# Gram blocks of a cross network in three float32r passes instead of one float32 product

**Profiler page.** The page is one execution under the profiler, slowest core; times in us unless marked ns, Lnnn a source line. Parts: engine busy times, 40 slices in busy tenths (PEclk is TensorE's granted clock), DMA queues, the critical chain, the costliest instruction groups (busy, mean ns, idle before and its releaser), DMA issues.

```text
span 1313.5 us, 19924 instructions
## 1 busy us (share of the span) xinstructions
PE 1270.3 (97%) x5616; PEld 973.4 (74%) x5616; DVE 1039.5 (79%) x3248; ACT 752.9 (57%) x2572; POOL 988.3 (75%) x708
## 2 busy tenths in 40 slices
PE   2898999999999999999999999999999999999998
PEld 2566777877777777777778877787777877777777
DVE  3798988678886888778887788868898678886783
ACT  1455666466654666556665566655666466654672
POOL 6889888768886788858886788867888768853563
PEclk9898999999999999999999999999999999999999
DMA  5543332123222432223222242222222134222000
GB/s 178 117 99 82 94 96 64 53 50 70 62 56 57 45 73 61 63 48 64 60 63 56 48 70 64 64 45 56 63 63 63 53 51 68 62 54 55 2 1 1
DMA packets 182084, 81.91 MB, mean 62 GB/s; under 512 B 139740, under 2 KB 151005, under 8 KB 181975
## 3 DMA queue, kind: packets, MB, share of 16 engines
q1 hardware_dynamic: 103518, 70.80, 21.4%
q10 hardware_dynamic: 68216, 7.29, 3.9%
q0 software_dynamic: 10240, 2.58, 2.8%
HBM read 74.12 MB, written 6.49 MB: 61 GB/s over the span
## 4 chain that ended last, share of the span: by engine, by line
PE 84%; DVE 10%; issue 3%; DMA 1%; POOL 1%; ACT 0%; SPq 0%; ACTq 0%; POOLq 0%; DVEq 0%
PE ps_ring L437 57%; PE ps_l L413 14%; DVE acc L758 8%; PE ps_mlp L457 5%; PE ps_ring L446 4%; PE ps_mlp L473 2%; PE ps_mlp L482 1%; DVE x1l L730 1%; POOL emb L359 1%; DVE sum_next L735 1%; DVE pairs L724 1%; PE ps_mlp L522 1%; DMA pairs<-x_dram 1%; DMA x_dram<-emb 0%; DMA emb<-in_table,rows_of 0%
## 5 line engine op out<-in xcount | busy, mean ns | idle before, releaser
L758 DVE SCALAR_TENSOR_TENSOR acc<-ps_ring,x0t,acc 128x128 f32<-128x128 f32 x2816 | 769.5, 343 | 184.2 <-PE ps_ring L437 184.1
L379 POOL TENSOR_TENSOR prod<-prod,later 128x1024 f32<-128x1024 f32 x192 | 460.1, 2396 | 226.2 <-ACT later L612 224.3
L437 PE MATMUL ps_ring<-wh,x1h 128*128 128x512 f32 (+1 forms) x1280 | 599.5, 468 | 13.4 <-DVE acc L758 10.7
L612 ACT ACTIVATE later<-ps_ring,x0t 128x128 f32<-128x128 f32 x1536 | 417.0, 383 | 333.4 <-PE ps_ring L437 321.7
L437 PE MATMUL ps_ring<-wl,x1h 128*128 128x512 f32 (+1 forms) x1280 | 500.1, 391 | 0.0
L437 PE MATMUL ps_ring<-wh,x1l 128*128 128x512 f32 (+1 forms) x1280 | 499.3, 390 | 0.0
L359 POOL DMA_INDIRECT emb<-in_table,rows_of x320 | 328.5, 1027 | 66.9 <-issue 39.0
L437 PEld LDWEIGHTS ps_ring<-wh,x1h 128*128 128x128 f32 x1280 | 242.3, 189 | 104.7 <-issue 36.0
L437 PEld LDWEIGHTS ps_ring<-wl,x1h 128*128 128x128 f32 x1280 | 242.7, 190 | 77.5 <-issue 34.7
L437 PEld LDWEIGHTS ps_ring<-wh,x1l 128*128 128x128 f32 x1280 | 241.5, 189 | 52.1
L413 PE MATMUL ps_l<-pairs,ws 117*128 117x512 f32 x448 | 229.6, 595 | 0.7 <-DVE pairs L724 0.7
(11 more groups left out here) (46 smaller groups left out, 362.3 us busy)
## 6 DMA issues: line engine op xcount, KB each, us to landing
pairs<-x_dram SPq DMA_DIRECT2D x221, 234.0 KB
same<-x_dram SPq DMA_DIRECT2D x32, 234.0 KB
emb<-in_table,rows_of POOLq DMA_INDIRECT x320
xt_dram<-spread ACTq DMA_DIRECT2D x32, 80.0 KB
x0t<-xt_dram SPq DMA_DIRECT2D x32, 80.0 KB, 3.1
gram<-in_w SPq DMA_DIRECT2D x3, 832.0 KB, 7.9
w<-in_w SPq DMA_DIRECT2D x13, 192.0 KB, 3.2
x_dram<-emb ACTq DMA_DIRECT2D x32, 72.0 KB, 2.6
```

Of the source, the lines that this page charges most:

```text
L379: nc.gpsimd.tensor_tensor(part, part, later[:, later_at(q, a), :, :], ALU.add).then_inc(s_fold, 1)
L437: mm = nc.tensor.matmul(out, x[:, g % 2, P * s:P * s + P], w[:, cols], start=(m == 0), stop=(m == 2))
L612: ins = nc.scalar.mul(to[:, i, P * n:P * n + P], ring("y", j, i)[:, P * n:P * n + P], x0t[:, g % 3, f % 4, 2 * h + i, f // 4:f // 4 + 1])
L758: nc.vector.scalar_tensor_tensor(to, src, x0, to, ALU.mult, ALU.add).then_inc(s_acc, 1)
```

**Starting point.**

- time, median of 3: 1314.68 us (1312.2 to 1315.1)
- profiled execution: 1315.27 us, span 1313.5 us
- granted TensorE clock, mean: 0.995
- TensorE busy: 1270.3 us, 97%
- TensorE weight loads: 973.4 us, 74%
- VectorE busy: 1039.5 us, 79%
- ScalarE busy: 752.9 us, 57%
- GpSimd busy: 988.3 us, 75%
- chain that ended last: TensorE 84%, VectorE 10%; L437 57%, L413 14%, L758 8%, L446 4%

**Reference program.**

```python
B, F, D = 1024, 39, 16
x0 = jnp.stack([tbl_f[ids[:, f]] for f in range(39)], axis=1)     # (1024, 39, 16)
xk, outs = x0, []
for W in (f0, f1, f2):            # (39*39, 128), (128*39, 128), (128*39, 128)
    z = jnp.einsum('bfd,bgd->bfgd', x0, xk).reshape(B, -1, D)
    xk = jnp.einsum('bpd,pm->bmd', z, W)
    outs.append(xk)
z = jnp.sum(jnp.concatenate(outs, axis=1), axis=-1)               # (1024, 384)
h = jnp.concatenate([z, dense_ctx], axis=1)                       # (1024, 400)
h = jnp.maximum(h @ W_top1 + b_top1, 0.0)
h = jnp.maximum(h @ W_top2 + b_top2, 0.0)
y = h @ W_top3
```

**Patch.** The Gram block is no longer one float32 matmul. x2 and the diagonal are each split in a high part of type float32r and a low part, the residue, and TensorE makes x2h x diagh, x2l x diagh and x2h x diagl in one accumulation. ScalarE copies x0 and x2 to float32r, VectorE subtracts to get the residues, and ScalarE makes two diagonals where it made one: its operations still go two by two, in eight slots instead of four. The slots in which the Gram blocks are made, and those of the layers on top, move to fit. In the diff only the new semaphores are left out.

```diff
@@ -50,7 +50,7 @@
 STORE_AT = 16
 SPREAD_AT = 12
 SECOND_STORE_AT = 9
-CTX_AT = 40
+CTX_AT = 45
 MULT_AT = (6, 8, 10, 12, 14, 16, 18)
 L1_AT = (0, 2, 4, 6, 8, 10, 12)
 HIGH_AT = 14
@@ -59,18 +59,22 @@
 FIRST_L1_AT = (5, 7, 8, 9, 11, 13, 14)
 FIRST_HIGH_AT = 16
 FIRST_LOW_AT = 17
-DIAG_AT = (3, 4, 6, 8)
+DIAG_AT = (3, 4, 6, 8, 11, 13, 14, 18)
+X0_HIGH_AT = 9
+X0_LOW_AT = 12
+X2_HIGH_AT = (16, 8)
+X2_LOW_AT = (19, 11)
 SUM1_AT = 70
-SUM2_AT = 15
-L3_AT = 15
+SUM2_AT = 18
+L3_AT = 18
 L3_STEP = 3
-SUM3_AT = 29
-H1_AT = (31, 32, 33, 34)
-RELU1_AT = 36
-H2_AT = (38, 39)
-RELU2_AT = 41
-Y_AT = 43
-OUT_AT = 45
+SUM3_AT = 32
+H1_AT = (34, 35, 36, 37)
+RELU1_AT = 39
+H2_AT = (41, 42)
+RELU2_AT = 44
+Y_AT = 46
+OUT_AT = 48
 
 
 def fields_of(k):
@@ -78,7 +82,7 @@
 
 
 def gram_at(c):
-    return (2, 5, 8, 11) if c == 0 else (7, 10, 13, 16)
+    return ((3, 6, 13, 15), (11, 13, 15, 17), (4, 7, 14, 17), (4, 7, 14, 17))[c]
 
 
 def l1_at(g):
@@ -173,7 +177,12 @@
         prod = sb("prod", [P, 2, 2, GF * P])
         later = sb("later", [P, LATER, 2, GF * P])
         x2t = sb("x2t", [P, 2, UNITS, P])
-        diag = sb("diag", [P, 2, UNITS, FC, UB])
+        x2h = sb("x2h", [P, 2, UNITS, P], F32R)
+        x2l = sb("x2l", [P, 2, UNITS, P], F32R)
+        x0h = sb("x0h", [P, 4, UNITS, GATHERS], F32R)
+        x0l = sb("x0l", [P, 2, 4, UNITS, GATHERS])
+        diagh = sb("diagh", [P, 2, UNITS, FC, UB], F32R)
+        diagl = sb("diagl", [P, 2, UNITS, FC, UB], F32R)
         gram = sb("gram", [P, FC, P])
 
         sum1_next = sb("sum1_next", [P, P])
@@ -439,13 +452,16 @@
                     mm.then_inc(s_y, 1)
 
             def gram_of(g, s):
-                pe.wait_ge(s_x2t, 2 * g + s // 2 + 1)
+                pe.wait_ge(s_x2h, 2 * g + s // 2 + 1)
+                pe.wait_ge(s_x2l, 2 * g + s // 2 + 1)
                 if s == 0:
                     pe.wait_ge(s_diag, g + 1)
                 emptied("gram", g, s)
-                nc.tensor.matmul(ring("gram", g, s)[:, 0:FC * UB], x2t[:, g % 2, s, :],
-                                 diag[:, g % 2, s, :, :].rearrange("p f b -> p (f b)"),
-                                 start=True, stop=True).then_inc(s_gram_ps, 1)
+                for m, (x, d) in enumerate(((x2h, diagh), (x2l, diagh), (x2h, diagl))):
+                    mm = nc.tensor.matmul(ring("gram", g, s)[:, 0:FC * UB], x[:, g % 2, s, :],
+                                          d[:, g % 2, s, :, :].rearrange("p f b -> p (f b)"),
+                                          start=(m == 0), stop=(m == 2))
+                mm.then_inc(s_gram_ps, 1)
 
             def tail(t, ut):
@@ -614,13 +630,27 @@
                                             x0t[:, g % 3, f % 4, 2 * h + i, f // 4:f // 4 + 1])
                     ins.then_inc(s_prod, 1)
 
+            def take_x0h(n):
+                act.wait_ge(*x0t_there(n))
+                wait(act, s_x0l, n)
+                nc.scalar.copy(x0h[:, :, :, :], x0t[:, n % 3, :, :, :]).then_inc(s_x0h, 1)
+
+            def take_x2h(g, h):
+                act.wait_ge(s_x2t, 2 * g + h + 1)
+                if h == 0:
+                    wait(act, s_gram_ps, UNITS * (g - 1))
+                nc.scalar.copy(x2h[:, g % 2, 2 * h:2 * h + 2, :], x2t[:, g % 2, 2 * h:2 * h + 2, :]
+                               ).then_inc(s_x2h, 1)
+
             def spread_fields(g, part):
                 if part == 0:
                     act.wait_ge(*x0t_there(g))
+                    act.wait_ge(s_x0l, g + 1)
                     wait(act, s_gram_ps, UNITS * (g - 1))
-                for b in (2 * part, 2 * part + 1):
-                    ins = nc.scalar.mul(diag[:, g % 2, :, :, b].rearrange("p s (j k) -> p j s k", j=4),
-                                        x0t[:, g % 3, :, :, :], mask[:, b:b + 1])
+                for to, src in ((diagh, x0t[:, g % 3, :, :, :]), (diagl, x0l[:, g % 2, :, :, :])):
+                    ins = nc.scalar.mul(
+                        to[:, g % 2, :, :, part].rearrange("p s (j k) -> p j s k", j=4),
+                        src, mask[:, part:part + 1])
                 if part == len(DIAG_AT) - 1:
                     ins.then_inc(s_diag, 1)
@@ -701,6 +731,14 @@
                         take_high(g + 1)
                     if g > 0 and u - 1 in gram_at(c):
                         take_gram(g - 1, gram_at(c).index(u - 1))
+                    if g == 0 and u == 1:
+                        take_x0h(0)
+                    if u == X0_HIGH_AT and g + 1 < ALL:
+                        take_x0h(g + 1)
+                    if u == X2_HIGH_AT[0]:
+                        take_x2h(g, 0)
+                    if u == X2_HIGH_AT[1] and g > 0:
+                        take_x2h(g - 1, 1)
                     if u in DIAG_AT:
                         spread_fields(g, DIAG_AT.index(u))
                     if t > 0:
@@ -709,8 +747,11 @@
                         act.wait_ge(s_zeros, 1)
                         wait(act, s_h1_ps, t)
                         act.dma_start(ctxt[0:CTX, :], t_ctx[t]).then_inc(s_ctx, LAND)
-            for s in range(UNITS):
-                take_gram(ALL - 1, s)
+            take_gram(ALL - 1, 0)
+            take_gram(ALL - 1, 1)
+            take_x2h(ALL - 1, 1)
+            take_gram(ALL - 1, 2)
+            take_gram(ALL - 1, 3)
             for ut in range(TSLOTS):
                 tail(TILES, ut)
             act.wait_ge(s_out, LAND * TILES)
@@ -735,6 +776,20 @@
                 nc.vector.tensor_reduce(sum1_next[:, CHUNK_B * c:CHUNK_B * c + CHUNK_B],
                                         ps_l1[:, :].rearrange("p (b i) -> p b i", i=DIM),
                                         AX_X, ALU.add).then_inc(s_sums, 1)
+
+            def take_x0l(n):
+                dve.wait_ge(s_x0h, n + 1)
+                wait(dve, s_diag, n - 1)
+                nc.vector.tensor_tensor(x0l[:, n % 2, :, :, :], x0t[:, n % 3, :, :, :],
+                                        x0h[:, :, :, :].bitcast(F32), ALU.subtract
+                                        ).then_inc(s_x0l, 1)
+
+            def take_x2l(g, h):
+                dve.wait_ge(s_x2h, 2 * g + h + 1)
+                place_of = slice(2 * h, 2 * h + 2)
+                nc.vector.tensor_tensor(x2l[:, g % 2, place_of, :], x2t[:, g % 2, place_of, :],
+                                        x2h[:, g % 2, place_of, :].bitcast(F32), ALU.subtract
+                                        ).then_inc(s_x2l, 1)
 
             def products(j):
                 q, k = place(j)
@@ -795,8 +850,17 @@
                         front(n, i)
                     if g + 1 < ALL and u == (LOW_AT if g else FIRST_LOW_AT):
                         take_low(g + 1)
+                    if g == 0 and u == 2:
+                        take_x0l(0)
+                    if u == X0_LOW_AT and g + 1 < ALL:
+                        take_x0l(g + 1)
+                    if u == X2_LOW_AT[0]:
+                        take_x2l(g, 0)
+                    if u == X2_LOW_AT[1] and g > 0:
+                        take_x2l(g - 1, 1)
                     if SLOTS * c + u == SUM1_AT:
                         move_sums(t)
+            take_x2l(ALL - 1, 1)
 
 
 def kernel(**inputs):
```

More of the change, by code:

```diff
@@ L226, in build @@
         s_x2t = sem("s_x2t")
+        s_x2h = sem("s_x2h")
+        s_x2l = sem("s_x2l")
+        s_x0h = sem("s_x0h")
+        s_x0l = sem("s_x0l")
         s_diag = sem("s_diag")
```

**After the run.** The kernel needs nearly the same time, 0.29% less.

The kernel after the change took 1310.86 us (1308.53 to 1312.34), before it 1314.69 us (1312.2 to 1316.86), 14 runs each: ratio 0.9971, 95% interval 0.9963 to 0.9979. It is 3.8 us faster, where the sum of the forecast had 7.5 (1307.2 us); the profiled spans are 1313.5 and 1309.9 us.

A forecast was written before the change was run, and what follows sets the result against it. The prediction took TensorE, 97% busy, to set the pace: 1314.7 less 11.5 for the Gram blocks, plus 3 for VectorE's subtractions and 1 for the tail, gave 1307.2 us; predicted 1307 us, range 1299 to 1318.

The forecast's parts named there:

- The saving per block: Each Gram block on TensorE: three float32r passes of 0.15 us make 0.45 us instead of 0.54, 0.09 us less.
- All on the path where TensorE is the limit: The 0.09 us saved counts in all 128 Gram blocks, 11.5 us in sum, as TensorE is 97% busy.
- a risk for what is added: VectorE's 0.85 us lengthen its gapless stretch in 32 chunks: +27 us, about 1330 us; with half, 1317; slower 0.16.
- The charge for VectorE's subtractions, 3 us: Subtractions take about 0.85 us per chunk, mostly in idle time ahead of VectorE's stretch; 0.1 us per chunk charged.
- ScalarE mostly waits for TensorE, so I expect that to vanish: ScalarE's added mask products and copies, some 6 us of a 41 us chunk, cost nothing, as it is 57% busy.
- The tail, 1 us: The new copy and subtraction in the tail, where nothing overlaps them, cost 1 us.

**Why the forecast had the direction right and the gain twice too large.**

**The main cause of what was measured.** Each of the 128 Gram blocks holds TensorE 0.44 us instead of 0.54, as one float32 product of 320 columns holds it as long as 3.7 float32r passes of 0.147 us, and three are made. That makes the kernel faster. Of the 12 to 13 us which that is worth, 3.8 were seen (1314.69 to 1310.86 us). The rest went in three places: 3.7 to 4.1 us in one new wait for a PSUM bank, 3 us where VectorE and not TensorE sets the time, and 1.4 us in the last chunk and tail, 3.0 in the profiled run, in which TensorE's clock fell there. About 1 us more lies at the start, where its cause stays open.

**The saving per block: right.** The forecast had 0.15 us for a float32r pass of 320 columns, the trace has 0.147; the saving of a block is 0.10 us where it had 0.09. The Trainium skill, "TensorE: Matmul & The Clock Gate", section "Back-to-back issue gap", gives N/2.4 + 2.5 ns as the gap of an isolated matmul of N columns at the full clock; an estimate from it for 320 columns is 136 ns. The trace shows 147 ns, and the measurement decides.

**"All on the path where TensorE is the limit": this step failed.** The 97% busy share is an average. In the third and fourth chunk of every tile VectorE runs without a gap for 7.63 us, and at its end TensorE waits for a bank that VectorE empties, before as after. (The forecast had such a stretch in each chunk; the first two chunks of a tile have none.) Two of the four Gram blocks lie inside that stretch (at slots 13 and 16 before, 14 and 17 after). A shorter block there only lengthens TensorE's waits: the one at slot 18 from 0.28 to 0.36 us, and a new one at slot 16 costs 0.11. So the fourth chunk got 0.21 us shorter and not 0.40, and over 16 chunks 3.0 us of the saving didn't count. It was shown with one more pass of 0.147 us in 32 blocks: at slots 14 and 17 the kernel had a ratio of 0.9955 to the one before, no slower than the whole change with 0.9971, and the chunks took the same time within 0.04 us; the same passes at slots 4 and 7 made the third and fourth chunk 0.28 and 0.30 us longer and the kernel 3.7 us slower than the change (ratio 0.9999). The forecast read the wait of 0.28 us at the stretch's end as a risk for what is added; it equally said that what is removed there is worth nothing.

**The charge for VectorE's subtractions, 3 us: about the right amount for the wrong reason.** With the subtractions cut to 10 and 16 columns the ratio was 0.9969, against 0.9971. The three take more than the 0.85 us of the forecast, by the distance to the next start mostly 0.23, 0.33 and 0.69 us. The first two fit in the idle time ahead of the stretch (0.80 us before the change, 0.17 left after it), the third lies behind a stretch, far ahead of the next one, and VectorE waits for TensorE after it; so they cost nothing in the steady part. About 3 us were lost at that stretch, but as the hidden savings above.

**"ScalarE mostly waits for TensorE, so I expect that to vanish": wrong by the largest single term.** No run took the added amount away by itself (131 us in all, 4.1 us a chunk, where the forecast had some 6), but ScalarE is 67% busy, and with it TensorE is held up by ScalarE in one place of a tile alone. What counted there was ScalarE's order. The change moved the first Gram block of every tile's second chunk to slot 11; ScalarE copies it out behind slot 12's eight products, a copy and a store, 4.4 us after it was started (729.41 to 733.82), and as the six banks go round TensorE loses 0.46 us at slot 14. Put one slot earlier, the block is emptied at once, the chunk takes 46.08 us instead of 46.54, and the kernel was 4.1 us faster than with the whole change (ratio 0.9940, 1308.2 us). The Trainium skill, "Perfetto Trace Analysis", section "Optimization Strategy", says that the same gap repeating on the engine that should be saturated can mean that SBUF or PSUM has run out for the next tile. The trace agrees, with a gap at one slot of every tile and a bank not yet emptied; but the six banks were enough once their reader came in time.

**The tail, 1 us: mis-sized, and most of the excess is the clock.** From the last chunk's start to the end it took 2.2 us more in the profiled run (53.27 to 55.50), although its own blocks should have saved 0.8: 3.0 us. The forecast had only the copy and the subtraction of x2's second half there. It left out that VectorE makes the residue of the first half behind its last 14 products, for which TensorE stood idle for 2.86 us. In the profiled run the clock fell right behind that wait (0.64 granted between 1288 and 1292 us, a mix of 1.2 and 2.4 GHz), and six of the eight h1 products took 0.43 us each instead of 0.22, so the last blocks started 1.6 us after their residue was there. In the run with the added passes at slots 4 and 7, whose tail is otherwise the same and whose clock stayed at 1.00, the part took an estimated 53.86 us (54.15 less two added passes), so the cost at the full clock is 1.4 us, the hidden savings of this chunk's stretch among them, and the lowered clock added 1.6. With that one subtraction ahead of the last 14 products the part took 53.45 us, 0.4 less than at the full clock in the old order, and the kernel 1309.6 us, 1.7 us better by the ratio, with intervals that overlap. The clock fell in three of the five profiled runs with the wait of 2.6 to 2.9 us and in neither of the two without it (the kernel before and the run with the earlier subtraction); that is too few to show that the wait brings it down, and how often it falls stays open.

**The start.** The fourth chunk began at 157.97 us before the change and at 156.5 to 158.2 in the six profiled runs with it in whole or in part. Eight blocks' savings of 0.8 us can't be told from that spread; how much of them is real stays open.

Taken together, by the profiled spans: 128 x 0.10 = 12.7 us saved (0.54 to 0.441 a block); 7 tiles x 0.73 us = 5.1 us lost between the fourth and the last chunk (of the 0.73, 0.46 in the second chunk and 0.38 in the stretches, less 0.11 for an old hold-up that is gone), 3.0 in the last chunk and tail, 1.0 at the start; 3.6 us are left. No run moved the slots alone, without the split blocks, so that 0.11 is read from the traces and not from a run of its own.

**What to carry to other kernels.**

Multiply a saving only by those places where the engine that saves sets the end: one recurring wait of that engine for another marks a stretch in which neither savings nor small costs count, and an added dummy operation inside and outside the stretch shows it in two runs. When an operation is moved in a fixed order with a ring of buffers, look at what its reader does in the very next slot; a reader with a third of its time free can still hold the ring. In a tail, an operation appended to a busy engine's queue waits for all that is queued ahead of it: 14 products, 4.1 us, here, of which 0.4 us counted at the full clock and more when the clock fell.

**What the runs showed that was not expected.**

- The same h1 products took 0.43 us each where the clock had fallen in the wait ahead of them or right behind it (six of eight in the whole change, all eight with the block put at slot 10), and 0.22 us where it had not. In the run with VectorE's subtractions cut to 10 and 16 columns TensorE had waited 2.61 us in the same place for the same subtraction, the clock was 1.00 from 1284 to 1292 us, and they took 0.22 us. In four profiled runs whose tails have the same instructions (the whole change, the block put at slot 10, the added passes at slots 14 and 17, and those at slots 4 and 7) the time from the last chunk's start to the end was 55.50, 56.72, 55.52 and 54.15 us; the clock fell in the first three and stayed at 1.00 in the last.
- VectorE has the longest gapless stretch, and 26 us of new busy time on it, 0.8 us a chunk, were free, as they lay where it still waits for TensorE afterwards; 0.1 us of TensorE's time saved inside the stretch was worth nothing.
